# A banked transformer kernel: rows 64 to 127 of X and Y kept one column aside, the bias of normalised rows on ScalarE, orders placed anew

## The chip, the cores and the metric

The kernel runs on one Trainium2 chip, on 8 cores at once. Each core takes two of the sixteen sequences and works alone; no data passes between cores. The metric is the device time of the slowest core in microseconds; the median of the runs shown is 532.82 us (532.5 to 533.0).

## The reference

The input x is 16 sequences of 256 tokens with 128 features. A first layer norm and a causal attention (key size 16) are added to x. Then six layers follow on the layer norm of the result, and their outcome is added too:

```python
def shift_tokens(t):                     # features 64..127 come from the token before
    a, s = jnp.split(t, 2, -1)
    s = jnp.pad(s, ((0, 0), (1, 0), (0, 0)))[:, :-1]
    return jnp.concatenate([a, s], -1)
def attn_layer(x, Wqkv, qs, ksc, Wo):    # 16 heads of 64
    q, k, v = heads(x @ Wqkv)
    q, k = l2norm(q) * qs, l2norm(k) * ksc
    q, k = rotary(q, scale), rotary(k, 1 / scale)
    return local_attention(q, k, v) @ Wo # windows of 32 see themselves and the one before
def ffn_layer(x, g, bln, W1, b1, W2, b2):
    xn = (x - mean) / sqrt(var + 1e-05) * g + bln
    a, gate = jnp.split(xn @ W1 + b1, 2, -1)
    return a * jax.nn.gelu(gate, approximate=False) @ W2 + b2
for i in range(6):
    x = attn_layer(shift_tokens(x), Wqkv[i], q_scale[i], k_scale[i], Wo[i]) + x
    x = ffn_layer(shift_tokens(x), ln_g[i], ln_b[i], W1[i], b1[i], W2[i], b2[i]) + x
```

## The kernel before, in words

**Tiles.** A core's two sequences make four tiles of 128 tokens (two per sequence, `NT` = 4). Over six layers that is 24 units u (`UNITS`); unit u needs the outcome of unit u - 4. Each unit has two groups of 8 heads, n = 2u and 2u + 1 (`CPU` = 2), so a name such as `scores(2u)` means the first group of heads of unit u. X (the stream between layers) and Y (after the attention) hold features on partitions and tokens on columns, with one column of zeros ahead; the token shift is a read of rows 64 to 127 one column to the left of rows 0 to 63, so `shifted` (line 233) gives two halves and what reads it runs twice, on 64 rows each.

**Steps of a unit.** ScalarE copies the shifted rows into `xs_hi` (`split_rows`, line 928), VectorE takes the rest into `xs_lo` (line 662). TensorE makes q, k and v of each group from three products, two of `xs_hi` (`project_high`, lines 365 and 366) and one of `xs_lo` (`project_low`, 372). ScalarE squares q and k (951); VectorE multiplies by cos and sin (`rotate_cos` 690, `rotate_sin` 702), sums the squares (`norms`, 707) and takes the inverse root in nine small steps (`root`, 592 to 603 and 724). GpSimd adds the two rotated parts (`add`, 1105) and multiplies by the root (`norm`, 1117). TensorE transposes q and k (387), ScalarE copies them (`queries`, `keys`), and `scores` (400, 406) follow. VectorE takes the top and subtracts it (747, 754), ScalarE the exponential, VectorE the total (760, 763), GpSimd scales (`scale`, 1109). TensorE transposes the probabilities (`probs_transposed`, 418), ScalarE copies them, `attend` (436) and `out_projection` (448) follow. VectorE adds X and writes Y (`add_attention`, 771). `centred_rows` (459) subtracts the mean over features by a product with a constant matrix, in two halves, the second behind the semaphore of the first. ScalarE squares, TensorE takes the variance (465), VectorE brings it in (740) and its root goes along with that of the heads; `root_rows` (471) spreads it, ScalarE copies it (`root_out`), VectorE multiplies (`normalise`, 779) and adds the bias (`add_bias`, 786). `hidden` (490), Gelu on ScalarE (1012), `gate` (792), `ffn_out` (501) and `add_ffn` (801, writes X) end the unit. After the last layer `finish` transposes X (514) and adds it to the stored tokens (816).

**Weights.** The weights of a layer are split as the rows are, in six chunks: `w_hi` by ScalarE, `w_lo` by GpSimd (1086). Two chunks go with each of the first three units of a layer, for the layer after it (`split_next_weights`); the fourth carries the rotary tables (`tables`, 1096). In layer 0 chunks are also split at the start, and the last layer has no next.

**What sets the order.** Each engine runs its instructions in the order written, and waits where a semaphore says so. The order of each engine is a hand-written list inside `for i in range(...)`: `at(i, lag)` yields unit i - lag, so one turn of the loop holds steps of several units. TensorE, VectorE, ScalarE and GpSimd have a list each (lines 519, 819, 1028 and 1131). SP issues the DMAs that spread v over the windows, loads of weights, and at the end one output DMA per tile behind the add of `finish`.

Of the kernel before, what the change touches and what calls it, by code (L numbers as in the profile page):

```python
# [50 lines left out]
ROOT = 9  # L51
# [66 lines left out]
FREE_Q = UNITS - 3  # L118


def out_units(i, lag):

    k = i - lag
    return [w for w in range(UNITS - NT, UNITS) if k == max(w + 1, FREE_Q)]


def build(nc, a, out):
    with ExitStack() as ctx:
# [68 lines left out]
        for r, room in enumerate(rooms):  # L197
# [16 lines left out]
            wo_done y_done xc_half fsq_ready var_done rb_done r_copied fn_mul fn_ready  # L214
# [82 lines left out]
        def _(pe):  # L297
# [50 lines left out]
            def project_high(n, which):  # L348
# [4 lines left out]
                if which < 2:  # L353
                    wait(pe, (W.rot_q, W.rot_k)[which], 2 * n)
                else:
                    wait(pe, W.v_out, n)
                    wait(pe, gate_done[0], turns["hidden"])
                    wait(pe, W.x_next, turns["out"])
                    turns["v"] += 1
                if n == 0:  # L360
                    pe.wait_ge(W.x_first, 1)
                wait(pe, W.xs_hi_ready, 2 * (u + 1))
# [5 lines left out]
            def project_low(n, which):  # L368

                u, hh = divmod(n, CPU)  # L370
                wait(pe, W.xs_lo_ready, 2 * (u + 1))
# [49 lines left out]
            def attend(n):  # L421
# [3 lines left out]
                if n == 0:  # L425
                    pe.wait_ge(W.x_first, B)
# [13 lines left out]
            def out_projection(u, hh):  # L440
# [3 lines left out]
                if hh == 0:  # L444
                    wait(pe, W.wo_load, 16 * (layer + 1))
                    wait(pe, W.fn_mul, u)
# [26 lines left out]
            def hidden(u, c):  # L473
# [4 lines left out]
                if c == 0:  # L478
                    turns["hidden"] += 1
                    wait(pe, W.v_out, turns["v"])  # L480
                    wait(pe, W.x_next, turns["out"])
# [12 lines left out]
            def ffn_out(u):  # L494

                wait(pe, W.v_out, turns["v"])
                wait(pe, W.x_next, turns["out"])
# [8 lines left out]
            def finish(w):  # L506
# [3 lines left out]
                wait(pe, W.x_next, w + 1)  # L510
# [6 lines left out]
            for i in range(UNITS + 6):  # L517
                for w in out_units(i, 3):
                    finish(w)
                for u in at(i, 1):  # L520
                    project_high(CPU * u + 1, 2)
                    project_low(CPU * u + 1, 2)
                for u in at(i, 0):
                    project_high(CPU * u, 0)
                for u in at(i, 2):
                    probs_transposed(CPU * u + 1)
                for u in at(i, 1):
                    scores(CPU * u)
                for u in at(i, 0):
                    project_low(CPU * u, 0)  # L530
                    if u == 0:
                        first_rows(1)
                for u in at(i, 3):
                    root_rows(u)
                for u in at(i, 0):
                    project_high(CPU * u, 1)
                for u in at(i, 2):
                    attend(CPU * u + 1)
                for u in at(i, 0):
                    project_low(CPU * u, 1)  # L540
                for u in at(i, 1):
                    transposes(CPU * u + 1, 0)
                for u in at(i, 3):
                    hidden(u, 0)
                    hidden(u, 2)
                for u in at(i, 1):
                    transposes(CPU * u + 1, 1)
                for u in at(i, 2):
                    out_projection(u, 0)
                for u in at(i, 1):  # L550
                    scores(CPU * u + 1)
                for u in at(i, 0):
                    project_high(CPU * u + 1, 0)
                for u in at(i, 3):
# [637 lines left out]
```

## Time and profile before

| | |
|---|---|
| median of the runs shown | 532.82 us |
| the profiled execution | 532.64 us |
| its span, first to last instruction | 530.6 us |
| TensorE busy | 467.4 us (88%) |
| VectorE busy | 460.6 us (87%) |
| ScalarE busy | 405.3 us (76%) |
| GpSimd busy | 328.1 us (62%) |
| chain that ended last | VectorE 38%, TensorE 37%, issue 12%, ScalarE 6% |

The span is that of the slowest core; the other seven lie between 527.4 and 530.5 us. Busy shares are over the whole span, with its start (loads, first attention, some 40 us) and its end, where the engines wait for each other. The matmul and the weight load of TensorE are separate rows and overlap. Rows of the timeline give start, duration, engine, line and operation; operations of one engine overlap a little, so the distance from start to start is what one costs.

### The profile page before, as it was taken

To read this page: it belongs to the slowest core of one execution; us is meant where nothing else is said; L and a number is where in the kernel's file an instruction comes from. 1 tells how busy PE (TensorE), PEld (TensorE's weight loads), DVE (VectorE), ACT (ScalarE), POOL (GpSimd) and SP (SyncE) were. 2 spreads that over 40 slices of the span, in tenths; PEclk is the share of its full clock that TensorE was granted. 3 is DMA by queue.
4 is the path that set the end of the run, shared out by engine and by line. 5 is a ranking of instruction groups with operands and counts; after the bars stand their busy time and mean duration, and the time that the engine had idled before them with its cause. 6 is when DMAs were issued, how large, how long until landed. Compare 5 with 4: busy or idle time off the path is not lost.

```text
span 530.6 us, 14664 instructions; the slowest of 8 cores (527.4 to 530.6 us)
## 1 busy us (share of the span) xinstructions
PE 467.4 (88%) x5188; PEld 378.6 (71%) x5188; DVE 460.6 (87%) x1240; ACT 405.3 (76%) x788; POOL 328.1 (62%) x298
## 2 busy tenths in 40 slices
PE   0553788999999999999999999999999999999985
PEld 0231566878878778887877877777787788787873
DVE  0477999899999999999999999999999999999743
ACT  0433666879889878988978988978898797797861
POOL 5133768866766765875866777667687675555500
PEclk9995889999999999999999999999999999999996
DMA  8303110125110044011071001061101221100100
GB/s 222 118 0 120 41 35 8 32 72 175 36 41 17 16 132 147 4 43 31 2 230 51 22 22 31 28 215 41 41 2 32 54 68 32 42 16 17 48 6 10
DMA packets 19891, 30.47 MB, mean 57 GB/s; under 512 B 2286, under 2 KB 12524, under 8 KB 19052
## 3 DMA queue, kind: packets, MB, share of 16 engines
q1 hardware_dynamic: 19676, 27.97, 17.4%
q10 hardware_dynamic: 144, 1.57, 1.1%
q8 instruction: 43, 0.70, 0.6%
q14 instruction: 28, 0.23, 0.1%
HBM read 18.26 MB, written 0.26 MB: 35 GB/s over the span
## 4 chain that ended last, share of the span: by engine, by line
DVE 38%; PE 37%; issue 12%; ACT 6%; POOL 3%; DMA 2%; DVEq 0%; ACTq 0%; POOLq 0%
PE bank L436 6%; DVE xs_lo L667 5%; PE bank L387 5%; PE bank L459 4%; DVE probs L754 4%; PE bank L365 3%; PE bank L372 3%; DVE turned L702 3%; ACT w_hi L883 3%; DVE rotated L690 3%; DVE root_t L594 3%; PE bank L448 2%; DMA x_tok<-in_x 2%; DVE ssq L707 2%; DVE total L760 2%
## 5 line engine op out<-in xcount | busy, mean ns | idle before, releaser
L1117 POOL TENSOR_TENSOR rotated<-rotated,root_y 128x512 f32<-128x512 f32 x96 | 99.4, 1046 | 105.3 <-DVE root_y L603 102.6
L1105 POOL TENSOR_TENSOR rotated<-rotated,turned 128x512 f32<-128x512 f32 x96 | 121.9, 1281 | 39.1 <-DVE turned L702 20.6
L372 PE MATMUL bank<-w_hi,xs_lo 128*128 128x512 f32 x144 | 66.4, 461 | 7.5 <-DVE xs_lo L667 7.5
L365 PE MATMUL bank<-w_lo,xs_hi 128*128 128x512 f32 x144 | 67.3, 468 | 6.1 <-DVE turned L702 4.1
L951 ACT ACTIVATE squares<-bank 128x512 f32<-128x512 f32 x96 | 57.0, 594 | 18.4 <-PE bank L372 17.8
L702 DVE TENSOR_TENSOR turned<-bank,tab 128x512 f32<-128x512 f32 x96 | 65.2, 679 | 3.0 <-ACT squares L951 1.6
L690 DVE TENSOR_TENSOR rotated<-bank,tab 128x512 f32<-128x512 f32 x96 | 65.0, 677 | 0.0
L707 DVE TENSOR_REDUCE ssq<-squares 128x8 f32<-128x512 f32 x96 | 63.0, 677 | 1.1 <-ACT squares L951 0.4
L883 ACT ACTIVATE pt<-bank 64x512 f32<-64x512 f32 x96 | 56.4, 588 | 6.2 <-PE bank L418 3.5
L436 PEld LDWEIGHTS bank<-pt,vring 128*64 128x64 f32 x1536 | 50.9, 137 | 12.6 <-issue 11.8
L406 PEld LDWEIGHTS bank<-k_t,qbd 128*64 128x64 f32 x1536 | 49.4, 139 | 13.3 <-issue 13.3
L366 PE MATMUL bank<-w_hi,xs_hi 128*128 128x512 f32 x144 | 58.1, 403 | 0.0
L436 PE MATMUL bank<-pt,vring 128*64 128x64 f32 x1536 | 57.6, 226 | 0.4 <-ACT pt L883 0.4
L1086 POOL TENSOR_TENSOR w_lo<-raw,w_hi 128x512 fp32r<-128x512 f32 x36 | 45.6, 1289 | 19.7 <-ACT w_hi L883 19.7
L387 PE MATMUL bank<-ident,rotated 128*128 128x128 f32 x384 | 54.5, 274 | 3.6 <-POOL rotated L1117 2.9
L883 ACT ACTIVATE qbd<-bank 64x512 f32<-64x512 f32 x96 | 56.6, 590 | 1.2
L406 PE MATMUL bank<-k_t,qbd 128*64 128x64 f32 (+1 forms) x1536 | 56.1, 227 | 0.0
L1109 POOL TENSOR_TENSOR probs<-probs,total 128x512 f32<-128x512 f32 x48 | 50.2, 1046 | 6.1 <-DVE total L763 6.1
L387 PEld LDWEIGHTS bank<-ident,rotated 128*128 128x128 f32 x384 | 45.0, 140 | 11.4 <-POOL rotated L1117 6.5
L448 PE MATMUL bank<-ot,wo 128*128 128x128 f32 x384 | 50.6, 275 | 0.0
L448 PEld LDWEIGHTS bank<-ot,wo 128*128 128x128 f32 x384 | 48.3, 191 | 1.9
L490 PE MATMUL bank<-f_n,w 128*128 128x128 f32 (+1 forms) x288 | 43.0, 287 | 1.2 <-DVE f_n L786 1.1
(115 smaller groups left out, 930.7 us busy)
## 6 DMA issues: line engine op xcount, KB each, us to landing
vring<-vring SPq DMA_DIRECT2D x48, 192.0 KB, 2.4
raw<-in_wqkv SPq DMA_DIRECT2D x5, 1536.0 KB, 10.4
wo<-in_wo SPq DMA_DIRECT2D x6, 512.0 KB, 5.6
w<-in_w SPq DMA_DIRECT2D x6, 341.0 KB
raw<-in_wqkv ACTq DMA_DIRECT2D x1, 1536.0 KB, 9.7
vring<-vring SPq DMA_DIRECT2D x24, 64.0 KB, 2.2
qks<-in_qks SPq DMA_DIRECT2D x6, 128.0 KB, 2.6
w<-in_w SPq DMA_DIRECT2D x6, 128.0 KB
```

What stands on the lines that cost most here:

```text
L365: mm(dst[:], xh, w_lo[:, buf, cols], start=True, stop=False)
L372: mm((p_q, p_k, p_v)[which][:], xs_lo[:, u % NT, :], w_hi[:, u // NT % 2, chunk_cols(hh * 3 + which)], start=False, stop=True).then_inc((W ...
L387: ins = transpose(bank[:, 128 * hp:128 * hp + 128], rotated[:, n % 2, s, 128 * hp:128 * hp + 128], ident[:])
L406: ins = mm(p_s[64 * p:64 * p + 64, at + skip:at + 2 * WIN], qbd[:, n % 2, hp, w, :, :].rearrange("p e t -> p (e t)"), k_t[:, slot, hp, WIN ...
L436: ins = mm(o[:, :, j, :], vring[:, n % RING_V, j, 128 * hp + DH * k:128 * hp + DH * k + DH], pt[:, n % 2, 2 * quad + j, p, :, WIN * k:WIN ...
L448: ins = mm(p_f[:, 0:TILE], wo[:, layer % 2, PAIRS * hh + k, :], ot[:, (CPU * u + hh) % RING_V, k, :], start=(hh == 0 and k == 0), stop=(hh ...
L690: v.tensor_tensor(rotated[:, n % 2, s, :].rearrange("p (h d) -> p h d", h=HPC), src, cos, ALU.mult).then_inc((W.rot_q, W.rot_k)[s], 1)
L702: v.tensor_tensor(turned[:, n % 2, s, :].rearrange("p (h x f) -> p h x f", h=HPC, x=2), swapped, sin, ALU.mult).then_inc((W.rot_q, W.rot_k ...
L707: v.tensor_reduce(ssq[:, n % 2, HPC * s:HPC * s + HPC], squares[:, n % 2, s, :].rearrange("p (h d) -> p h d", h=HPC), AX.X, ALU.add).then_ ...
L883: return A(dst, src, ACT.Copy)
L1105: gp.tensor_tensor(x, x, turned[:, n % 2, s, :], ALU.add).then_inc((W.add_q, W.add_k)[s], 1)
L1117: gp.tensor_tensor(x, x, root_y[:, n % 2, HPC * s:HPC * s + HPC].unsqueeze(2).to_broadcast([128, HPC, DH]), ALU.mult).then_inc((W.norm_q, ...
```

## The change

X and Y keep rows 64 to 127 one column to the right, so that the shifted read is one slice of all 128 rows; writes of X and Y become two halves instead. The centring product, the copy into `xs_hi` and the difference into `xs_lo` are one instruction each. `normalise` writes back into PSUM, and the bias is added by ScalarE with an Identity that writes `f_n`. The lists of all four engines are placed anew, `finish` among them. The core of the diff:

```diff
         def shifted(src, b, t):
+            return src[:, b, TILE * t:TILE * t + TILE]
+        def halves(b, first, width):
             for lo in (0, 64):
-                off = TILE * t + 1 - lo // 64
-                yield slice(lo, lo + 64), src[lo:lo + 64, b, off:off + TILE]
+                off = first + lo // 64
+                yield slice(lo, lo + 64), slice(off, off + width)
...
             def centred_rows(u):
-                wait(pe, W.y_done, u + 1)
-                for half, (rows, src) in enumerate(shifted(Y, b, t)):
-                    wait(pe, W.xc_half, 2 * u + half)
-                    ins = mm(p_f[:, 128:256], centre[rows, :], src, start=(half == 0), stop=(half == 1))
-                    ins.then_inc(W.xc_half, 1)
+                wait(pe, W.y_done, 2 * u + 2)
+                wait(pe, W.fn_ready, u)
+                mm(p_f[:, 128:256], centre[:], shifted(Y, b, t), start=True, stop=True).then_inc(W.xc_done, 1)
...
             def finish(w):
-                transpose(p_q[:, 128 * k:128 * k + 128], X[:, b, 1 + TILE * t:1 + TILE * t + TILE], ident[:]
-                          ).then_inc(W.fin_tr, 1)
+                for half, (rows, cols) in enumerate(halves(b, TILE * t, TILE)):
+                    wait(pe, W.fin_tr, 2 * k + half)
+                    first = 128 * k + 64 * half
+                    transpose(p_q[:, first:first + 64], X[rows, b, cols], ident[rows, rows]).then_inc(W.fin_tr, 1)
...
 VectorE
             def split_rows(u):
-                for rows, src in shifted(X, b, t):
-                    v.tensor_tensor(xs_lo[rows, u % NT, :], src, xs_hi[rows, u % NT, :].bitcast(F32), ALU.subtract
-                                    ).then_inc(W.xs_lo_ready, 1)
+                v.tensor_tensor(xs_lo[:, u % NT, :], shifted(X, b, t), xs_hi[:, u % NT, :].bitcast(F32), ALU.subtract
+                                ).then_inc(W.xs_lo_ready, 1)
             def add_attention(u):
-                v.tensor_tensor(Y[:, b, cols], p_f[:, 0:TILE], X[:, b, cols], ALU.add).then_inc(W.y_done, 1)
+                for rows, cols in halves(b, TILE * t, TILE):
+                    v.tensor_tensor(Y[rows, b, cols], p_f[rows, 0:TILE], X[rows, b, cols], ALU.add
+                                    ).then_inc(W.y_done, 1)
             def normalise(u):
-                v.scalar_tensor_tensor(f_n[:], p_f[:, 128:256], vecs[:, layer, V_G:V_G + 1], f_r[:],
+                v.scalar_tensor_tensor(p_f[:, 128:256], p_f[:, 128:256], vecs[:, layer, V_G:V_G + 1], f_r[:],
                                        ALU.mult, ALU.mult).then_inc(W.fn_mul, 1)
-            def add_bias(u):
-                v.tensor_scalar(f_n[:], f_n[:], vecs[:, layer, V_B:V_B + 1], None, ALU.add).then_inc(W.fn_ready, 1)
...
 ScalarE
+            def add_bias(u):
+                wait(act, W.fn_mul, u + 1)
+                for c in range(len(FCH)):
+                    wait(act, w1_done[c], u)
+                A(f_n[:], p_f[:, 128:256], ACT.Identity, bias=vecs[:, u // NT, V_B:V_B + 1]).then_inc(W.fn_ready, 1)
```

`add_ffn` writes X in two halves in the same way, and the first rows are copied into X in two halves. `out_projection` now waits for `fn_ready` of the unit before instead of `fn_mul`. The new lists, one turn each, with the lag in brackets (2u and 2u+1 are the head groups, q k v or 0 1 2 what is meant):

```
TensorE: low q 2u+1 [3], probs_transposed 2u [4], out_projection 1 [5], high k 2u+1 [3], ffn_out [6],
  low k 2u+1 [3], transposes k 2u [3], centred_rows [5], attend 2u [4], variance [5], high q 2u [2],
  transposes q 2u [3], high+low v 2u [3], high k, low q, low k 2u [2], probs_transposed 2u+1 [4],
  high+low v 2u+1 [3], scores 2u [3], first_rows(1) [2], root_rows [5], attend 2u+1 [4],
  transposes q, k 2u+1 [3], hidden 0 [5], out_projection 0 [4], hidden 2 [5], scores 2u+1 [3],
  hidden 1 [5], high q 2u+1 [2], finish [8]
VectorE: cos k, sin k 2u+1 [4], split_later_rows [3], norms k, q 2u+1 [4], variance [6], root 2u+1 0..8 [4],
  norms k, q 2u [3], normalise [6], top, centre 2u [4], finish [15], cos k, cos q, sin k 2u [3],
  root 2u 0 [3], sin q 2u [3], total 2u [4], root 2u 1 [3], top 2u+1 [4], gate 0 [6], root 2u 2..8 [3],
  gate 1 [6], centre 2u+1 [4], gate 2 [6], add_attention [5], cos q, sin q 2u+1 [3], add_ffn [6], total 2u+1 [4]
ScalarE: queries, keys 2u+1, exponents 2u [7], gelu 0 2 1 [9], square q 2u+1 [6], probs_out 2u,
  exponents 2u+1 [7], ffn_squares [8], square k 2u+1 [6], split_later_rows [5], keys 2u [6], outputs 2u [7],
  queries, values 2u [6], square q, k 2u [5], probs_out 2u+1 [7], values 2u+1 [6], root_out [8],
  split_next_weights [6], add_bias [8], outputs 2u+1 [7]
GpSimd: norm k 2u+1, tables [17], add k 2u [16], split_next_weights, scale 2u [17], norm k, add q, norm q 2u,
  add q 2u+1 [16], scale 2u+1 [17], add k, norm q 2u+1 [16]
```

## Rows read from the trace of the kernel before

**Rows 1.** Windows, three periods: length, busy (count) PE PEld DVE ACT POOL, clock, DMA.
```profile
115.18:134.08 18.90, 18.34 (x222) 15.15 (x220) 17.86 (x49) 15.73 (x31) 12.52 (x13) 1.00 0.53 166
153.29:172.43 19.14, 18.37 (x221) 15.17 (x219) 18.19 (x48) 16.80 (x33) 13.66 (x13) 1.00 0.09 26
458.58:477.72 19.14, 18.39 (x222) 15.19 (x220) 18.18 (x49) 15.86 (x31) 11.19 (x11) 1.00 0.09 26
```

**Rows 2.** Timeline of TensorE, one period: start, duration, operation, count, wait before.
```profile
307.01 0.51 PE L372 MATMUL bank<-w_hi,xs_lo 128*128 128x512 f32 x1 [0.35 <-DVE xs_lo L667]
307.35 0.39 PE L471 MATMUL bank<-ident,root_y 128*128 128x128 f32 x2
...
311.79 1.06 PE L448 MATMUL bank<-ot,wo 128*128 128x128 f32 x8
312.69 0.38 PE L400 MATMUL bank<-wmask,ident_b 128*128 128x512 bf16 x1
...
314.08 0.50 PE L365 MATMUL bank<-w_lo,xs_hi 128*128 128x512 f32 x1
...
314.64 0.61 PE L490 MATMUL bank<-f_n,w 128*128 128x128 f32 x4
...
318.52 1.03 PE L459 MATMUL bank<-Y,centre 64*128 64x128 f32 x4 [0.35 <-DVE Y L771]
...
320.31 1.03 PE L387 MATMUL bank<-ident,rotated 128*128 128x128 f32 x8
321.27 1.20 PE L436 MATMUL bank<-pt,vring 128*64 128x64 f32 x32
```

**Rows 3.** Timeline of VectorE in the same period.
```profile
308.19 0.34 DVE L779 SCALAR_TENSOR_TENSOR f_n<-bank,vecs,f_r 128x128 f32<-128x128 f32 x1
...
309.18 1.14 DVE L786 TENSOR_SCALAR f_n<-f_n,vecs 128x128 f32<-128x128 f32 x1
...
313.22 0.67 DVE L702 TENSOR_TENSOR turned<-bank,tab 128x512 f32<-128x512 f32 x1
313.82 0.28 DVE L724 TENSOR_SCALAR ssq<-ssq 128x16 f32<-128x16 f32 x1
...
318.18 0.28 DVE L771 TENSOR_TENSOR Y<-bank,X 128x128 f32<-128x128 f32 x1
...
322.82 0.16 DVE L740 TENSOR_SCALAR ssq<-bank 128x1 f32<-128x1 f32 x1 [0.29 <-PE bank L465]
```

**Rows 4.** Timeline of GpSimd in the same period.
```profile
309.19 1.05 POOL L1117 TENSOR_TENSOR rotated<-rotated,root_y 128x512 f32<-128x512 f32 x1
310.19 2.51 POOL L1086 TENSOR_TENSOR w_lo<-raw,w_hi 128x512 fp32r<-128x512 f32 x2
...
315.27 1.04 POOL L1109 TENSOR_TENSOR probs<-probs,total 128x512 f32<-128x512 f32 x1
```

**Rows 5.** Timeline of VectorE while the kernel fills.
```profile
44.77 1.19 DVE L598 SCALAR_TENSOR_TENSOR vring<-vring 128x2 f32<-128x2 f32 x1
...
66.71 1.16 DVE L724 TENSOR_SCALAR ssq<-ssq 128x16 f32<-128x16 f32 x1
```

**Rows 6.** Timeline of GpSimd while the kernel fills.
```profile
43.46 2.48 POOL L1086 TENSOR_TENSOR w_lo<-raw,w_hi 128x512 fp32r<-128x512 f32 x2 [12.19 <-ACT w_hi L883]
```

**Rows 7.** Groups by line and form: busy us, mean ns, idle before.
```profile
L667 DVE TENSOR_TENSOR xs_lo<-X,xs_hi 64x128 fp32r<-64x128 f32 x48 | 29.5, 615 | 1.4 <-ACT xs_hi L883 0.6
```

**Rows 8.** Timeline of VectorE at the end.
```profile
527.44 0.35 DVE L801 SCALAR_TENSOR_TENSOR X<-bank,vecs,Y 128x128 f32<-128x128 f32 x1 [1.31 <-PE bank L501]
528.36 0.29 DVE L816 TENSOR_TENSOR x_tok<-x_tok,bank 128x128 f32<-128x128 f32 x1 [0.57 <-PE bank L514]
```

**Rows 9.** Timeline of ScalarE in the steady period of rows 2.
```profile
307.78 0.28 ACT L883 ACTIVATE f_r<-bank 128x128 f32<-128x128 f32 x1 [1.16 <-PE bank L471]
...
315.28 0.37 ACT L1012 ACTIVATE hid<-bank,vecs 128x128 f32<-128x128 f32 x1 [0.25 <-PE bank L490]
```

**Rows 10.** Timeline of TensorE at the end.
```profile
527.85 0.47 PE L514 MATMUL bank<-ident,X 128*128 128x128 f32 x1 [0.45 <-DVE X L801]
```

More of the change, by code:

```diff
@@ L115, in next_tables, with last_units @@
     return layer + 1 < DEPTH and k == CHUNKS // 2
[L118 to L124, printed above, removed]
+def last_units(i, lag):
+    return [i - lag] if UNITS - NT <= i - lag < UNITS else []
 def build(nc, a, out):
@@ L480, in hidden @@
                     wait(pe, W.v_out, turns["v"])
-                    wait(pe, W.x_next, turns["out"])
+                    wait(pe, W.x_next, 2 * turns["out"])
                 elif c == 1:
@@ L496, in ffn_out @@
                 wait(pe, W.v_out, turns["v"])
-                wait(pe, W.x_next, turns["out"])
+                wait(pe, W.x_next, 2 * turns["out"])
                 turns["out"] += 1
@@ new lines, in _ @@
+            for i in range(UNITS + 11):
+                for u in at(i, 3):
+                    project_low(CPU * u + 1, 0)
+                for u in at(i, 4):
+                    probs_transposed(CPU * u)
+                for u in at(i, 5):
+                    out_projection(u, 1)
+                for u in at(i, 3):
+                    project_high(CPU * u + 1, 1)
+                for u in at(i, 6):
+                    ffn_out(u)
+                for u in at(i, 3):
+                    project_low(CPU * u + 1, 1)
+                    transposes(CPU * u, 1)
+                for u in at(i, 5):
+                    centred_rows(u)
+                for u in at(i, 4):
+                    attend(CPU * u)
+                for u in at(i, 5):
+                    variance(u)
+                for u in at(i, 2):
+                    project_high(CPU * u, 0)
+                for u in at(i, 3):
+                    transposes(CPU * u, 0)
+                    project_high(CPU * u, 2)
+                    project_low(CPU * u, 2)
+                for u in at(i, 2):
+                    project_high(CPU * u, 1)
+                    project_low(CPU * u, 0)
+                    project_low(CPU * u, 1)
+                for u in at(i, 4):
+                    probs_transposed(CPU * u + 1)
+                for u in at(i, 3):
@@ L521, in _ @@
                     project_high(CPU * u + 1, 2)
                     project_low(CPU * u + 1, 2)
-                for u in at(i, 0):
-                    project_high(CPU * u, 0)
+                    scores(CPU * u)
                 for u in at(i, 2):
[L526 to L530, printed above, removed]
                     if u == 0:
                         first_rows(1)
+                for u in at(i, 5):
+                    root_rows(u)
@@ L533, in _ @@
+                for u in at(i, 4):
+                    attend(CPU * u + 1)
                 for u in at(i, 3):
-                    root_rows(u)
-                for u in at(i, 0):
-                    project_high(CPU * u, 1)
-                for u in at(i, 2):
[L538 to L552, printed above, removed]
-                    project_high(CPU * u + 1, 0)
-                for u in at(i, 3):
-                    hidden(u, 1)
-                for u in at(i, 0):
-                    project_low(CPU * u + 1, 0)
-                    project_high(CPU * u + 1, 1)
@@ L574, in _ @@
-                for u in at(i, 1):
-                    attend(CPU * u)
-                for u in at(i, 2):
-                    variance(u)
+                    transposes(CPU * u + 1, 0)
+                    transposes(CPU * u + 1, 1)
+                for u in at(i, 5):
+                    hidden(u, 0)
+                for u in at(i, 4):
+                    out_projection(u, 0)
+                for u in at(i, 5):
+                    hidden(u, 2)
+                for u in at(i, 3):
+                    scores(CPU * u + 1)
@@ L578, in _ @@
+                for u in at(i, 5):
+                    hidden(u, 1)
+                for u in at(i, 2):
+                    project_high(CPU * u + 1, 0)
+                for u in last_units(i, 8):
+                    finish(u)
         @block.vector
```

241 lines of the change are left out of this document (109 added, 132 removed).

## The prediction, made before the change was timed

> **What bounds the kernel now.** I read the windows of one tile's period first. From 115 to 497 us the trace repeats twenty periods; three of them stand in [rows 1]: 18.90 us (a period that carries the rotary tables; five of the twenty are so) and 19.14 us (the others, the second row with a split of the next layer's weights, the third, in the last layer, without). TensorE is busy 18.3 to 18.4 us of each and VectorE 17.9 to 18.2, ScalarE at most 16.8. So two engines are full, and what remains of their idle time must be looked for in the order of time. On TensorE [rows 2] I find two waits of 0.35 us, for `xs_lo` and for `Y`, and the centring product, which takes 1.03 us because its second half waits on the semaphore of its first. On VectorE [rows 3] I find one wait, 0.29 us for the variance, and operations longer than their size explains: the bias of the normalised rows takes 1.14 us for 128 columns, the product before it of the same size 0.34. It starts at 309.18 and ends at 310.32, when GpSimd's operation of 309.19 to 310.24 [rows 4] is over. The same is seen where the kernel fills: a step on two columns takes 1.19 us from 44.77 to 45.96 [rows 5], and GpSimd's pair of `w_lo` ends at 45.94 [rows 6]; a root step on 16 columns takes 1.16 [rows 5]. So a VectorE operation that reads only SBUF is held until the GpSimd operation under way ends. Reads of PSUM (cos, sin, top, centre) and the reduces are not.
>
> **VectorE.** Removed per tile: the bias, 1.14 less the 0.07 by which an operation overlaps the next (a sin of 0.67 us starts 0.60 before its follower [rows 3]), 1.06; and the pair of splits (615 ns each in the mean, 1.23 for both [rows 7]). The one split that takes their place costs 0.28 when free (the duration of `Y`, as wide [rows 3]) and up to a GpSimd operation, 1.05 [rows 4], when held. Added: a second half of `Y` and of `X`. An operation on 64 rows is no shorter than on 128, so the second halves cost the durations of now, 0.28 for `Y` [rows 3] and 0.35 for `X` [rows 8], less an overlap of 0.07 to 0.1 each: 0.45 for both. The period's VectorE work is then 19.14 - 0.29 (wait) - 1.06 - 1.23 + 0.28 + 0.45 = 17.3 us without any hold.
>
> **TensorE.** Four half products (two passes each) become two: 1.03 us falls to about 0.25, a quarter of the 0.90 that four such products take from start to start (311.79 to 312.69 [rows 2]). Packed, its period is 19.14 - 0.35 - 0.35 - 0.78 = 17.7 us. ScalarE: one copy fewer, one Identity more, bounded by the plain copy of `f_r` at 0.28 below and the Gelu with a bias at 0.37 above [rows 9]; nothing in sum, and ScalarE has over 2 us of room. The Identity stands ahead of the exponentials, in their table, so no table load is added.
>
> **The orders.** The edits alone would thus give some 17.7 to 18.2 us. But the new order of GpSimd puts the split of the next layer's weights between `add(2u,1)` and `scale` of the tile ahead, and TensorE's new order asks for that `scale` earlier (`probs_transposed(2u)` now comes before `out_projection(u,1)` and not behind it). I follow the loop that closes in one period. From the end of `scores(2u)`: `root_rows` 0.39 [rows 2] and the copy of `f_r` 0.28 [rows 9], 0.76 with the handovers, `normalise` 0.38, top 0.67, centre, two cos and sin of the next tile 0.6 each with 0.67 for the last, together 4.35 us [rows 3]; then GpSimd: add 1.24, as a `w_lo` of the same size, two `w_lo` 2.5, scale 1.04, with handovers of 0.05 to 0.1 together 4.85 us [rows 4]; then TensorE from `probs_transposed(2u)` to the end of the next `scores(2u)`: four transposes 0.48 (half of 320.31 to 321.27), out projection 0.90, high products 0.56 (314.08 to 314.64), `ffn_out` 0.65 (six passes against the out projection's eight), low 0.34 (307.01 to 307.35), transposes 0.48, centring 0.25, attend 1.15, variance 0.25, high 0.5, transposes 0.48, the value products 0.85, high 0.5, two lows 0.55, transposes 0.48, values 0.85, scores 1.45 (1.39 from 312.69 to 314.08 and the last end) [rows 2]: 10.7 us; the same section as packed period less the work outside it (17.7 - 7.0 for `root_rows`, attend, transposes, three `hidden`, out projection, scores, one high and one low product) gives 10.7 too, and with the shorter steps of products that follow each other 10.4. Sum 19.6 to 19.95 us in a period with a weight split. That is more than the 19.14 of now, in which `w_lo` stands ahead of both adds, at 310.19, and `scale` is done at 316.31 [rows 4], before TensorE comes to its transposes.
>
> VectorE comes to the same. Step 1 of the root of head group 0 now meets the first `w_lo` (held 0.9 us), steps 2 and 3 meet the second and `scale` (held 1.0 together), and the split meets `scale` of group 1 (0.3 to 0.5). 17.3 + 2.3 = 19.6. I take 19.7 for a period with weights. Without them the loop is 2.5 us shorter (17.1 to 17.4) and TensorE's own 17.7, VectorE's 17.3 plus 0.2 and 0.5 of holds: 18.0, bounded by 17.5 (no hold) and 18.4. There are 12 periods with weights among the twenty (three tiles of each of layers 1 to 4; those of layer 0 lie in the fill) and 8 without. New: 12 x 19.7 + 8 x 18.0 = 380.4 us; now: 5 x 18.90 + 15 x 19.14 = 381.6. The steady part gives 1.2 us.
>
> **Fill, drain and tail.** Fill (before 115 us): the first key products no longer wait for `first_rows(1)`, so the first root starts earlier; then GpSimd's queue of add, norm, add, add holds the steps of the second root, by up to 1.16 us each as in [rows 5], and it ends about when it does now. Three weight periods follow there, with the feed-forward steps partly missing. I take +0.5, bounds -1.5 and +3. Drain: three centring products without their wait, against one more handover from VectorE to ScalarE for the bias: -0.7, bounds -2 and 0. Tail: VectorE's `finish` stands at lag 15, nine turns behind `add_ffn`, so all four come after the last `X`, and `finish(21)` to `finish(23)` on TensorE each wait for the one before on VectorE. Now only the last follows the last `X`: transpose 0.47, add 0.29 [rows 8, 10]. Each of the three links will be two 64-row transposes, the second behind the first's semaphore (0.75 to 0.9), an add 0.29 and 0.1 of handovers: 1.15 to 1.3, so 3 x 1.2 + 0.29 for `finish(20)` + 0.26 for the second half of `X` - 0.86 now = +3.3 us, bounds +2.5 and +4. SP's four output DMAs are issued one after another behind these; the last still follows the last add, as now.
>
> Sum against the profiled execution (532.64 us, span 530.6 and 2.0 around it): -1.2 + 0.5 - 0.7 + 3.3 = +1.9, so 534.5; the median of the runs shown is 532.82, 0.2 above, so 534.7 us.
>
> **The rivals.**
> (a) Holds vanish. If VectorE's steps fall between GpSimd's operations, periods are bounded by the loop and by TensorE: 12 x 19.6 + 8 x 17.6 = 376.0, 5.6 us less than now, with the same ends (+3.1): 532.8 - 5.6 + 3.1 = 530.3 us; with the fill and the drain at their lower bounds 527. For it: most root steps stand clear of GpSimd's work in the order, as it waits for their end. Against: step 1 is queued just when `w_lo` runs, and 1.14 and 1.19 us [rows 3, 5] show what that costs.
> (b) The split of the weights is hidden after all, all twenty periods at 18.0: 360, 21.6 less, +3.1: 514.3 us. Only if a wait of the loop above is not real; each link is a wait or an order of the program.
> (c) On the slow side: step 0 of the root of group 0 follows the sin on which `add(2u,1)` waits. If GpSimd gets there first, the step is held for the whole add, 1.16 us as in [rows 5] where it is 0.28 in the steady period [rows 3]. In weight periods most of it is hidden (the steps behind wait for `w_lo` anyway, +0.2), in the others VectorE is the bound and it costs 1.0: 12 x 19.9 + 8 x 19.0 = 390.8, 9.2 above now, +3.1: 545.1 us. The point from which it decides: VectorE issues its step 0.60 us after the sin's start, GpSimd wakes 0.67 + 0.08 after it; 0.15 us of lead. The Trainium skill (SBUF — State Buffer, section Who interferes with whom) says that whichever of the two issues first has the shared pair of ports for its whole instruction. By that rule the step of VectorE goes first and the add waits 0.1 us, so (c) would not happen by this and the time stays that of the forecast; no row here shows a VectorE operation ahead of a GpSimd one by so little, so (c) keeps a chance.
>
> **How the numbers follow.** Forecast 0.45 (532 to 538), (a) 0.26 (527 to 532), (b) 0.06, (c) 0.23. The measurement can tell 0.2%, 1.1 us, from no change: 531.8 to 533.9 is the same. The forecast gives 0.30 slower, 0.10 same, 0.05 faster; (a) gives 0.23 faster and 0.03 same, (b) 0.06 faster, (c) 0.23 slower: faster 0.34, same 0.13, slower 0.53. The bounds of the terms (weight periods 19.6 to 20.1, others 17.5 to 18.4, ends) span 525 to 547; with (a) and (c) inside and (b) left out the range is 525 to 545.5.
>
> **What would show it.** Right: periods that alternate between about 19.7 (three of four, layers 0 to 4) and 18.0, the last layer's at 18.0; TensorE idle before `probs_transposed` with `scale` as releaser, 1 to 2 us in weight periods only; a root step (L592) of about 1 us in them; the centring line at 24 products with no wait on itself; three links of 1.2 us after the last `X`. Wrong: periods all alike near 18 mean (b); root step 0 (L724) above 1 us in every period means (c); no idle time before `probs_transposed` means that the loop is shorter than I summed. The forecast is wrong above all if the share between weight and other periods is not what sets the sum.

## The result, and the profile after

The changed kernel takes 545.25 us (median; 543.16 to 548.61), against 532.71 for the kernel before on the same chip: ratio 1.024, 95% interval [1.019, 1.030]. The forecast was 534.7. The profiled execution took 545.97 us, with a span of 544.2, so its trace has 13.6 us more span than that of before (530.6).

Windows of one core, four stretches (length, busy and count of PE, PEld, DVE, ACT, POOL, clock, DMA share, GB/s): two periods in which the next layer's weights are split, one without, and the end.

```profile
133.91:153.62 19.71, 17.18 (x211) 14.63 (x212) 18.90 (x50) 16.72 (x33) 13.65 (x12) 1.00 0.10 28
250.81:272.09 21.28, 18.86 (x215) 16.51 (x216) 19.05 (x49) 16.65 (x33) 13.72 (x12) 0.92 0.07 20
349.38:367.28 17.90, 17.39 (x211) 14.67 (x212) 17.02 (x50) 16.03 (x31) 12.61 (x12) 1.00 0.54 178
500.60:544.20 43.60, 30.52 (x291) 25.45 (x291) 19.36 (x66) 18.48 (x36) 5.22 (x5) 0.77 0.07 19
```

They answer to [rows 1]. A period now starts at its `xs_lo`. Of the twelve weight periods eight take 19.68 to 19.72 us (19.7 was forecast) or, for one, 20.07; the other four take 20.2 to 21.3, and these are the ones with a granted clock of 0.92 instead of 1.00, in the mean of the period. The eight without weights take 17.7 to 18.1 (forecast 18.0).

Timeline of TensorE in the period from 309.94 (start, duration, line, operation, count, idle before and releaser), answering to [rows 2]:

```profile
313.67 0.49 PE L469 MATMUL bank<-ident,root_y 128*128 128x128 f32 x2
...
320.47 0.39 PE L372 MATMUL bank<-w_hi,xs_lo 128*128 128x512 f32 x1
322.85 0.66 PE L418 MATMUL bank<-ident,probs 128*128 128x128 f32 x4 [1.99 <-POOL probs L1114]
...
326.04 0.39 PE L458 MATMUL bank<-Y,centre 128*128 128x128 f32 x2
```

VectorE, answering to [rows 3]:

```profile
317.89 0.16 DVE L724 TENSOR_SCALAR ssq<-ssq 128x16 f32<-128x16 f32 x1
...
319.39 1.21 DVE L593 TENSOR_SCALAR root_y<-ssq 128x16 int32<-128x16 int32 x1
...
321.37 0.45 DVE L595 TENSOR_TENSOR root_t<-root_y 128x16 f32<-128x16 f32 x1
321.86 0.97 DVE L597 SCALAR_TENSOR_TENSOR root_t<-root_t,ssq 128x16 f32<-128x16 f32 x1
```

GpSimd, answering to [rows 4]:

```profile
318.05 1.28 POOL L1110 TENSOR_TENSOR rotated<-rotated,turned 128x512 f32<-128x512 f32 x1 [2.53 <-DVE turned L702]
319.29 2.50 POOL L1091 TENSOR_TENSOR w_lo<-raw,w_hi 128x512 fp32r<-128x512 f32 x2
321.75 1.04 POOL L1114 TENSOR_TENSOR probs<-probs,total 128x512 f32<-128x512 f32 x1
```

The centring is two records with no wait on itself, as forecast. `probs_transposed` waits 1.99 us for `scale`, which ends at 322.79 behind the two `w_lo`. From the end of `scores(2u)`, at 313.74, to `probs_transposed` it is 9.1 us (4.35 + 4.85 = 9.2 forecast), and from there to the end of the next scores 10.6 (10.7 forecast). On VectorE three root steps are held until GpSimd's operation ends, 1.21, 0.45 and 0.97 us where a free one takes 0.17: 2.1 us in all. Between 135 and 440 us VectorE waits for another engine eight times only, 4.2 us in all, and never in a period of 19.7.

Step 0 of the root (L724) begins 0.16 us ahead of GpSimd's add and takes 0.16 us, so rival (c) did not occur. By the Trainium skill (SBUF — State Buffer, section Who interferes with whom) whoever issues first has the shared pair of ports for its whole instruction; the row agrees, with the step at 317.89 unslowed and the add at 318.05. It does not show that the add was made to wait, since the prediction has the add 0.15 us behind the step by itself.

What the periods do not explain is the clock. The same two lines in a period whose clock falls:

```profile
264.47 1.11 PE L418 MATMUL bank<-ident,probs 128*128 128x128 f32 x4 [1.81 <-POOL probs L1114]
265.38 1.92 PE L448 MATMUL bank<-ot,wo 128*128 128x128 f32 x8
```

Four transposes take 1.11 us instead of 0.66 and the out projection 1.92 instead of 1.06, right after TensorE sat idle for 1.8 us: most of it ran at 1.2 GHz and not at 2.4. The trace of before shows 1.00 from 115 to 497 us.

Divided by the ends of VectorE's roots (L603 before, L604 now; root (t,1) is that of the second head group of tile t), the 13.6 us are:

| Stretch | before | after | difference | forecast |
|---|---|---|---|---|
| fill: root (0,1) at 60.58 / 59.48 to root (3,1) at 114.96 / 119.47; the start is 1.1 earlier | 54.4 | 60.0 | +4.5 up to the end | +0.5 |
| twenty periods, to root (23,1) at 496.64 / 503.50 | 381.7 | 384.0 | +2.35 | -1.2 |
| drain, to the last `X` at 527.44 / 536.57 | 30.8 | 33.1 | +2.3 | -0.7 |
| tail, to the end of the last add at 528.65 / 541.19 | 1.2 | 4.6 | +3.4 | +3.3 |
| to the end of the span | 1.95 | 3.0 | +1.05 | 0 |

TensorE in the drain of the changed kernel, and then the two lines of before that answer to its last two:

```profile
516.24 0.66 PE L418 MATMUL bank<-ident,probs 128*128 128x128 f32 x4 [1.40 <-POOL probs L1114]
517.96 0.80 PE L469 MATMUL bank<-ident,root_y 128*128 128x128 f32 x2 [1.06 <-DVE root_y L604]
518.69 2.03 PE L436 MATMUL bank<-pt,vring 128*64 128x64 f32 x32
```

```profile
510.87 0.49 PE L471 MATMUL bank<-ident,root_y 128*128 128x128 f32 x2 [1.42 <-DVE root_y L603]
511.29 1.20 PE L436 MATMUL bank<-pt,vring 128*64 128x64 f32 x32
```

Timeline of VectorE and of SyncE at the end, answering to [rows 8]:

```profile
536.57 0.73 DVE L794 SCALAR_TENSOR_TENSOR X<-bank,vecs,Y 64x128 f32<-64x128 f32 x2 [1.29 <-PE bank L499]
537.34 0.29 DVE L809 TENSOR_TENSOR x_tok<-x_tok,bank 128x128 f32<-128x128 f32 x1
538.52 0.29 DVE L809 TENSOR_TENSOR x_tok<-x_tok,bank 128x128 f32<-128x128 f32 x1 [0.90 <-PE bank L515]
...
540.90 0.29 DVE L809 TENSOR_TENSOR x_tok<-x_tok,bank 128x128 f32<-128x128 f32 x1 [0.90 <-PE bank L515]
```

```profile
537.65 3.90 SPq L293 DMA_DIRECT2D out<-x_tok  x4
```

Three links of 1.19 us, as forecast (1.2). All four output transfers are issued in them, to 541.55; before, only the last one stood there.

### The profile page after: what moved, and what is told of

Read it like the earlier page. It is cut to its first block and busy times, and to the rows that moved or that the text cites. A ratio compares the mean times of both kernels' runs of the same rounds, so it can differ in the third digit from the quotient of the medians.

```text
span 544.2 us, 14531 instructions; the slowest of 8 cores (537.6 to 544.2 us)
## 1 busy us (share of the span) xinstructions
PE 452.1 (83%) x5097; PEld 377.7 (69%) x5144; DVE 469.6 (86%) x1240; ACT 407.2 (75%) x790; POOL 329.2 (60%) x298
## 5 line engine op out<-in xcount | busy, mean ns | idle before, releaser
L365 PE MATMUL bank<-w_lo,xs_hi 128*128 128x512 f32 x144 | 71.6, 497 | 6.1 <-DVE turned L702 3.0
L945 ACT ACTIVATE squares<-bank 128x512 f32<-128x512 f32 x96 | 54.5, 596 | 17.8 <-PE bank L372 17.8
L707 DVE TENSOR_REDUCE ssq<-squares 128x8 f32<-128x512 f32 x96 | 61.1, 677 | 0.7 <-ACT squares L945 0.7
L436 PE MATMUL bank<-pt,vring 128*64 128x64 f32 x1536 | 59.5, 231 | 0.7 <-ACT X L877 0.7
L387 PE MATMUL bank<-ident,rotated 128*128 128x128 f32 x384 | 57.1, 282 | 3.1 <-POOL rotated L1122 3.1
L418 PE MATMUL bank<-ident,probs 128*128 128x128 f32 x192 | 31.4, 288 | 32.0 <-POOL probs L1114 31.6
L436 PEld LDWEIGHTS bank<-pt,vring 128*64 128x64 f32 x1536 | 52.8, 141 | 6.8 <-issue 1.5
L1091 POOL TENSOR_TENSOR w_lo<-raw,w_hi 128x512 fp32r<-128x512 f32 x36 | 45.4, 1285 | 18.2 <-ACT w_hi L877 18.2
L372 PE MATMUL bank<-w_hi,xs_lo 128*128 128x512 f32 x144 | 55.8, 415 | 0.0
L448 PE MATMUL bank<-ot,wo 128*128 128x128 f32 x384 | 55.1, 290 | 0.0
L418 PEld LDWEIGHTS bank<-ident,probs 128*128 128x128 f32 x192 | 22.4, 144 | 45.5 <-POOL probs L1114 42.3
```

Source lines behind the costliest of these rows:

```text
L365: mm(dst[:], xh, w_lo[:, buf, cols], start=True, stop=False)
L372: mm((p_q, p_k, p_v)[which][:], xs_lo[:, u % NT, :], w_hi[:, u // NT % 2, chunk_cols(hh * 3 + which)], start=False, stop=True).then_inc((W ...
L387: ins = transpose(bank[:, 128 * hp:128 * hp + 128], rotated[:, n % 2, s, 128 * hp:128 * hp + 128], ident[:])
L436: ins = mm(o[:, :, j, :], vring[:, n % RING_V, j, 128 * hp + DH * k:128 * hp + DH * k + DH], pt[:, n % 2, 2 * quad + j, p, :, WIN * k:WIN ...
L707: v.tensor_reduce(ssq[:, n % 2, HPC * s:HPC * s + HPC], squares[:, n % 2, s, :].rearrange("p (h d) -> p h d", h=HPC), AX.X, ALU.add).then_ ...
```

## The experiments

"Weight periods" are those that split the next layer's weights. A VectorE operation is called held when it lasts until a GpSimd operation ends, and free when it takes its own time. Periods are read from one profiled execution of each kernel.

**1. The split of the weights moved out of the loop.**

```diff
+                for u in at(i, 17):
+                    split_next_weights(u)
                 for u in at(i, 16):
                     add(CPU * u, 1)
                 for u in at(i, 17):
-                    split_next_weights(u)
                     scale(CPU * u)
```

> The changed kernel, with GpSimd's split of the next layer's weights one place earlier: ahead of add(2u,1), where GpSimd waits 2.5 us for VectorE, and not between that add and scale(2u). Theory A (the loop scores, root_rows, normalise, cos and sin, add, w_lo, scale, probs_transposed closes in 19.7 us only because w_lo lies in it, and TensorE's wait of 2 us in it lets the granted clock fall): the twelve periods of 19.7 to 21.3 us become 18.0 to 18.3, the clock stays 1.00 there, no wait of 2 us before probs_transposed; 516 to 520 us in all. Theory B (VectorE's small steps held by GpSimd set the period, wherever w_lo stands): the steps meet other GpSimd operations, periods stay above 19 us, 535 us or more.

511.45 us, ratio to before 0.960 [0.958, 0.962]. The periods take 17.7 to 17.9 us, the last one 18.1, at clock 1.00. Theory B (held wherever `w_lo` stands) is refuted. The clock and the missing wait are as in A, whose periods (18.0 to 18.3) are 0.1 above those measured; the total is 4.5 us below its range, and the fill, which ends 6.5 us earlier, is not in what A lists. GpSimd and VectorE in one of the periods:

```profile
293.64 2.51 POOL L1091 TENSOR_TENSOR w_lo<-raw,w_hi 128x512 fp32r<-128x512 f32 x2
296.20 1.28 POOL L1110 TENSOR_TENSOR rotated<-rotated,turned 128x512 f32<-128x512 f32 x1
```

```profile
293.64 0.69 DVE L754 TENSOR_TENSOR probs<-bank,top 128x512 f32<-128x512 f32 x1
294.25 1.28 DVE L690 TENSOR_TENSOR rotated<-bank,tab 128x512 f32<-128x512 f32 x2
...
297.55 0.17 DVE L593 TENSOR_SCALAR root_y<-ssq 128x16 int32<-128x16 int32 x1
```

The pair of `w_lo` now fills GpSimd's idle time (2.5 us before the add, above) and lies beside VectorE's reads of PSUM, none of which is longer for it. So one position in GpSimd's order costs the whole loss and more: 33.8 us, of which 12 x 1.8 = 22 are the periods, about 5 the clock in them and 6.5 the fill. This run cannot tell the loop through `scale` from the holds on VectorE, since it takes `w_lo` out of both; experiments 5 to 7 do.

**2. The clock: TensorE kept busy in the wait.** Eight identity products ahead of the wait for `scale`, in weight periods.

```diff
+                wait(pe, W.qbd_out, 2 * turns["q"])
+                if n % CPU == 0 and next_chunks(n // CPU):
+                    for j in range(8):
+                        mm(p_a[:, 0:128], ident[:], ident[:], start=True, stop=True)
                 wait(pe, W.scaled, n + 1)
-                wait(pe, W.qbd_out, 2 * turns["q"])
```

> The changed kernel, with eight products of the identity with itself (2 us, into the bank that the transposes of the probabilities overwrite) queued on TensorE before its wait for scale(2u), in periods with a weight split only. Nothing is faster by itself. Theory A (TensorE's idle 2 us lets the granted clock fall afterwards): clock 1.00 in the steady windows, all twelve weight periods at 19.7 us, 5 us less there and 1 to 3 us less in the fill: 538 to 541 us. Theory C (the clock falls for the load of the chip or at random): still two to four periods of 20.2 to 21.3 us per profile and 545 us or more, since TensorE now does more.

539.31 us, ratio 1.0125 [1.010, 1.015]: added work that computes nothing takes 5.9 us off, as theory A has it. All twelve weight periods are 19.71 to 19.73 long; windows as above:

```profile
211.62:231.33 19.71, 19.47 (x229) 16.57 (x228) 18.89 (x49) 16.70 (x33) 13.63 (x12) 1.00 0.10 29
231.33:251.05 19.72, 19.44 (x229) 16.57 (x228) 18.92 (x49) 16.71 (x33) 13.66 (x13) 1.00 0.10 29
```

The fill stretch of the table falls from 60.0 to 59.0 us, so the clock is 1.0 of its excess. The 59.0 that are left are three weight periods of 19.7 each.

**3. The edits with the orders of before.** The functions of the change; all orders as they were, and ScalarE's list with one entry more, which is the part shown.

```diff
                     square(CPU * u, 0)
+                for u in at(i, 4):
+                    add_bias(u)
```

> The edits of the change (one centring product, one split on each of ScalarE and VectorE, bias on ScalarE behind square(2u,0), halves of X and Y) with the four orders of the kernel before. By the sums of the prediction VectorE has 17.3 us of work and TensorE 17.7, w_lo stands where nothing waits: periods of 17.7 to 18.5 us, 510 to 520 us. Rival: the old orders were fitted to the old waits, another wait takes the place of the removed ones and periods stay near 18.8: 526 us or more.

530.68 us, ratio 0.996 [0.995, 0.997]: the rival is right, and the sums (510 to 520) are refuted. TensorE behind the centring:

```profile
315.94 0.49 PE L462 MATMUL bank<-Y,centre 128*128 128x128 f32 x2 [0.21 <-DVE Y L774]
317.46 0.47 PE L369 MATMUL bank<-w_lo,xs_hi 128*128 128x512 f32 x1 [1.03 <-issue]
```

The centring is short, and the next product, whose bank needs the second half of `X` (done at 317.25), stands for 1.03 us. VectorE has less work but stands idle more, 17.0 us between 133 and 455 us against 4.9 before. Periods are 19.1 and 18.7 (19.14 and 18.90 before): the edits alone bring almost nothing, since other waits take the place of the ones removed.

**4. The orders with the functions of before.** Two half products, two splits, the bias on VectorE; the new orders. The part shown is VectorE's list.

```diff
                 for u in at(i, 6):
                     normalise(u)
+                    add_bias(u)
```

> The functions of the kernel before (two half products, two splits, the bias on VectorE behind the product) with the orders of the changed one. Loop theory: the loop of 19.7 us gets the longer centring (+0.78) and the bias on VectorE (+0.3 free to +1.06 held), so weight periods 20.8 to 21.5 us and the others, by VectorE, 18.9 to 19.3: 12 x 21.1 + 8 x 19.1 = 406 us for the twenty, 38 above the 368 (12 x 19.7 + 8 x 17.9 less nothing for the clock, 380) ... that is 26 above the changed kernel's 380: 565 to 575 us. Rival (the new orders alone cost no more than the weight split, +0.6 us in twelve periods): 540 to 545 us.

600.21 us, ratio 1.130 [1.126, 1.135]: 25 us above the range of 565 to 575, and far from the rival's. Five of the twelve weight periods, at clock 1.00, take 21.5 to 21.75 (20.8 to 21.5 were expected); the other seven take 23.2 to 24.6, and all seven have a clock of 0.86 or 0.93 in place of 1.00. The fill is 8.5 us longer than that of the changed kernel. Timeline of VectorE:

```profile
342.24 1.83 DVE L664 TENSOR_TENSOR xs_lo<-X,xs_hi 64x128 fp32r<-64x128 f32 x2
...
348.84 0.73 DVE L783 TENSOR_SCALAR f_n<-f_n,vecs 128x128 f32<-128x128 f32 x1
...
354.11 1.21 DVE L589 TENSOR_SCALAR root_y<-ssq 128x16 int32<-128x16 int32 x1
```

So under the new orders the edits are worth 55 us, what the clock adds included, and under the old ones 2. Neither half can be judged without the other.

**5. One of the two `w_lo` moved.** `split_next_weights` divided: its first chunk stands where experiment 1 put both, the second stays.

```diff
-                for c in next_chunks(u):
+                for c in next_chunks(u)[k:k + 1]:
```

> The first chunk's w_lo stays ahead of add(2u,1), as in the run with both ahead; only the second stays between add(2u,1) and scale. Loop theory (the period is the loop from scores to scores, in which each w_lo of 1.24 us lies once): weight periods 19.71 - 1.24 = 18.5 us, the others 17.9, TensorE's wait before probs_transposed about 0.6 us instead of 1.9. Taking both out of the loop cut 1.8 us of period and gave 33.8 us in all; 1.24 of 1.8 gives 23, so about 522 us, 518 to 527. Rival (VectorE's holds set the period: 17.3 us of work and the holds; step 1 of the root is free again, steps 2 and 3 and the split still meet w_lo and scale): weight periods 19.0 to 19.4, 532 to 538 us.

525.73 us, ratio 0.988 [0.986, 0.990]; weight periods 18.70 us. The loop was expected to give 18.5, the holds 19.0 to 19.4, so the period lies between the two; the total lies in the range of the loop theory (518 to 527). By the expectations alone the run speaks for the loop. VectorE:

```profile
308.45 1.20 DVE L593 TENSOR_SCALAR root_y<-ssq 128x16 int32<-128x16 int32 x1
...
310.43 0.22 DVE L595 TENSOR_TENSOR root_t<-root_y 128x16 f32<-128x16 f32 x1
```

Here only 1.03 + 0.05 us are held. 18.70 less these is 17.6; 19.71 less the 2.1 of the changed kernel is 17.6 too, and VectorE waits for nothing in either period. That pointed to VectorE all the same, and made the next two runs the deciding ones.

**6. `probs_transposed` later on TensorE.** GpSimd and VectorE untouched.

```diff
-                for u in at(i, 4):
-                    probs_transposed(CPU * u)
                 for u in at(i, 5):
                     out_projection(u, 1)
                 for u in at(i, 3):
                     project_high(CPU * u + 1, 1)
+                for u in at(i, 4):
+                    probs_transposed(CPU * u)
```

> All edits and GpSimd's order as in the changed kernel; on TensorE alone probs_transposed(2u) stands behind out_projection(u,1) and the high key product, as before the change. Loop theory: 0.90 + 0.28 us of TensorE's work leave the loop, GpSimd's w_lo stay where they are: weight periods 19.71 - 1.2 = 18.5 us, about 522 us, 518 to 527. Rival (the holds of VectorE by w_lo set the period, 17.3 + 2.3 us): weight periods stay at 19.6 to 19.7 and the time at 543 to 546 us.

551.68 us, ratio 1.037 [1.035, 1.039]; weight periods 19.70 to 19.72 in six of the twelve and 20.2 to 20.9 in the others: the rival is right for the shortest period, and the loop theory (18.5) is refuted. The total is above both ranges (the rival's was 543 to 546). TensorE, then VectorE:

```profile
327.06 0.66 PE L418 MATMUL bank<-ident,probs 128*128 128x128 f32 x4 [0.63 <-POOL probs L1114]
327.55 0.39 PE L499 MATMUL bank<-hid,w 128*128 128x128 f32 x2
328.40 0.49 PE L499 MATMUL bank<-hid,w 128*128 128x128 f32 x2 [0.46 <-DVE hid L785]
```

```profile
323.60 1.20 DVE L593 TENSOR_SCALAR root_y<-ssq 128x16 int32<-128x16 int32 x1
...
326.07 0.97 DVE L597 SCALAR_TENSOR_TENSOR root_t<-root_t,ssq 128x16 f32<-128x16 f32 x1
```

1.2 us of TensorE's work left the loop through `scale`, and the wait only changed its name: `ffn_out` now waits for VectorE's `hid`, which is queued behind the root steps that `w_lo` and `scale` hold. Why this run is another 6 us slower than the changed kernel stays open in part. Its periods in the last layer are 18.4, not 17.9, and in the two of 20.9 VectorE waits for ScalarE's copy `f_r`: 0.81 us at 182.18.

**7. `scale` ahead of the two `w_lo`.**

```diff
-                    split_next_weights(u)
                     scale(CPU * u)
+                    split_next_weights(u)
```

> On GpSimd scale(2u) goes ahead of the two w_lo instead of behind them; all else as in the changed kernel. scale is then done 2.5 us earlier and probs_transposed waits for nothing, but the same three GpSimd operations still stand in one row from the add on, and VectorE's root steps still meet them. Theory now (after the run in which moving probs_transposed alone changed nothing): VectorE is full with 17.3 us of work and 2.3 us of holds, so weight periods stay at 19.5 to 19.8 us; TensorE's idle time is spread over several short waits instead of one of 2 us, so its clock falls less: 538 to 545 us. Rival (the loop through scale alone set the period): weight periods 17.9 to 18.2 us, 512 to 518 us.

549.53 us, ratio 1.033 [1.031, 1.034]; weight periods 19.76 to 19.90. TensorE and VectorE:

```profile
324.77 0.64 PE L418 MATMUL bank<-ident,probs 128*128 128x128 f32 x4
...
328.34 0.49 PE L499 MATMUL bank<-hid,w 128*128 128x128 f32 x2 [1.35 <-DVE hid L785]
```

```profile
324.76 1.20 DVE L597 SCALAR_TENSOR_TENSOR root_t<-root_t,ssq 128x16 f32<-128x16 f32 x1
326.00 1.20 DVE L599 SCALAR_TENSOR_TENSOR root_y<-root_t,root_y 128x16 f32<-128x16 f32 x1
```

`scale` is early, `probs_transposed` waits for nothing, and the period stays. The two `w_lo` now hold two other root steps for the same 2.1 us. The rival, that the loop through `scale` alone sets the period, is refuted. The total missed its range (538 to 545): the periods that follow the weight periods of a layer take 18.9 here, as VectorE waits 0.80 us in them for ScalarE's copy `f_r`, and the fill is 2.1 us longer, which was not expected.

**8. `finish` spread over the drain.** On TensorE, then on VectorE (behind `softmax_centre`):

```diff
-                for u in last_units(i, 8):
+                for u in last_units(i, 7):
                     finish(u)
...
-                for u in last_units(i, 15):
+                for u in last_units(i, 8):
                     finish(u)
```

> The changed kernel, with finish one turn earlier on TensorE (lag 7) and seven turns earlier on VectorE (lag 8), so that only the last two adds follow the last X. If the three chained links after the last X are a plain addition at the end: two links of 1.19 us go, and the last output DMA no longer meets the ones before it (3.0 us after the last add against 1.9): 2.4 to 3.5 us less, 542 to 543 us. If something else ends last anyway: no change.

545.53 us, ratio 1.024 [1.022, 1.027]: no gain, where 542 to 543 was expected of a plain addition. VectorE:

```profile
536.06 0.29 DVE L809 TENSOR_TENSOR x_tok<-x_tok,bank 128x128 f32<-128x128 f32 x1 [4.14 <-PE bank L515]
536.26 0.86 DVE L785 SCALAR_TENSOR_TENSOR hid<-bank,vecs,hid 128x128 f32<-128x128 f32 x3
```

Two links left the tail, but an add that waits for its transpose stands ahead of the three `hid`, on which the last `X` hangs, and the drain is 1.6 us longer (34.6 against 33.1).

**9. Experiment 1 with `finish` behind everything else of its turn.** On both engines; on TensorE behind `variance`, on VectorE as the last entry of its list. The lines shown go into both lists, and the entries at lags 8 and 15 go out.

```diff
+                for u in last_units(i, 7):
+                    finish(u)
```

> w_lo ahead of add(2u,1), and finish() at lag 7 on both engines, on TensorE behind variance and on VectorE at the end of the turn, so that only the last one or two follow the last X and none stands ahead of a gate on which another engine waits. Theory (each link behind the last X costs 1.2 us): two to three links fewer, 2.4 to 3.5 us less than with w_lo early alone: 508 to 509 us. Rival (the links move into the drain, where they hold up gates as at lag 8 behind centre): no gain, 511 to 512 us.

510.35 us, ratio 0.959 [0.957, 0.961], 1.1 us less than experiment 1: between the two expectations. Its intervals and those of experiment 1 overlap. The tail is 2.4 us shorter than in experiment 1 and the drain 0.7 longer. TensorE in the drain is still slow:

```profile
485.72 2.03 PE L436 MATMUL bank<-pt,vring 128*64 128x64 f32 x32
487.68 1.22 PE L488 MATMUL bank<-f_n,w 128*128 128x128 f32 x4
488.70 1.86 PE L448 MATMUL bank<-ot,wo 128*128 128x128 f32 x8
```

**10. TensorE kept busy in the drain.** As 9, with identity products ahead of three waits (8 before the last `probs_transposed`, 8 and 18 before the last two `root_rows`, as here).

```diff
+                if u >= UNITS - 2:
+                    wait(pe, W.rot_k, 2 * CLOCKS)
+                    wait(pe, W.sq_k, CLOCKS)
+                    for j in range(8 if u == UNITS - 2 else 18):
+                        mm(p_k[:, 0:128], ident[:], ident[:], start=True, stop=True)
                 wait(pe, root_step[1], ROOT * (u + 3))
```

> The version with w_lo early and finish at lag 7, and identity products (8, 8 and 18 of 128 columns) on TensorE in the last three long waits of the drain: before the last probs_transposed and before the last two root_rows. Theory (the attention and out projection after those waits take 2.03 and 1.86 us instead of 1.20 and 1.06 because the granted clock fell while TensorE idled, and the last feed-forward 2.93 instead of 1.9): they fall back to 1.2 and 1.1, some 1.6 to 2.5 us of the end come back, 508 to 509 us. Rival (the clock doesn't follow these waits, or what is behind is hidden by ScalarE's Gelu): 510 to 511 us.

508.45 us, ratio 0.956 [0.954, 0.958], the fastest version of this study.

```profile
486.33 1.20 PE L439 MATMUL bank<-pt,vring 128*64 128x64 f32 x32
487.56 0.71 PE L496 MATMUL bank<-f_n,w 128*128 128x128 f32 x4
488.11 1.06 PE L451 MATMUL bank<-ot,wo 128*128 128x128 f32 x8
```

The clock of the last 40 us is 0.99 against 0.79, and from root (23,1) to the last `X` it is 32.2 us against 33.4. The medians are 1.9 us apart, the spans 1.8, and the intervals of the ratio just touch, so the gain is likely rather than certain; the durations of the products differ clearly.

## Why the prediction was wrong, by its steps

The sign was right and the size was not: +12.5 us measured (ratio 1.024), +1.9 forecast. The range, 525 to 545.5, held the time by 0.25 us only, and by way of rival (c), which did not happen: that the time came out at the 545.1 of (c) is chance. The forecast's own range was 532 to 538.

- **Removals.** The centring product and the bias leave their engines as summed, and the `xs_lo` is free at 0.28 us in every steady period, so the hold of 0.3 to 0.5 that was put on it did not occur. "The edits alone would thus give some 17.7 to 18.2 us" is wrong: experiment 3 gives 18.7 and 19.1. The forecast's sum does not use it.
- **Weight periods 19.7, others 18.0:** both right, for periods at full clock. Two paths were summed, the loop through `scale` (19.6 to 19.95) and VectorE with its holds (17.3 + 2.3). Experiments 6 and 7 show that VectorE's is the bound by itself: without TensorE's wait for `scale` the period stays. Its parts are 17.6 + 2.1, so a sum of work 0.3 too small and one of holds 0.2 too large cancel, which is luck. Whether the loop alone would also keep 19.7 was not tried.
- **Rivals.** (a) fell: three steps are held in each weight period. (b) fell in the changed kernel, where the wait is real, but experiment 1, with one line moved, came near its 514 us. (c) fell, by 0.16 us.
- **The twenty periods, -1.2, measured +2.35: a term was missing.** The prediction named the idle 1 to 2 us of TensorE as a sign and gave it no cost beyond its length. The clock fell behind it in four of twelve periods, 0.5 to 1.6 us each. Experiment 2 shows it: with the wait filled all twelve are at 19.72, the twenty take 379.5 us (380.4 was forecast, 384.0 measured), and the kernel is 5.9 us faster.
- **The fill, +0.5 (to +3), measured +4.5: the step that failed is "Three weight periods follow there, with the feed-forward steps partly missing", priced at +0.5.** They are not shortened by what is missing: from root (0,1) on they take 3 x 19.7 and 1.0 for the clock, 60.0 against 54.4 before. The step ahead of it, that the second root "ends about when it does now", erred the other way: root (0,1) ends 1.1 us earlier. With `w_lo` early the same stretch takes 53.2.
- **The drain, -0.7 (to 0), measured +2.3: the order was left out of it.** With the edits alone the stretch is 0.24 shorter (30.56), so the term that was summed was a third of its size, and the sign comes from the order: `probs_transposed` waits 1.40 us for `scale` at 516.24, `root_rows` 1.06 at 517.96, and the attention behind these takes 2.03 us where the one of before took 1.20, though it followed a wait too. Experiment 10 takes 1.2 us off such a drain (32.2 against the 33.4 of experiment 9) by holding the clock; the 1.4 us by which 32.2 is above the 30.8 of before are not the clock's, and which wait of the new orders they belong to stays open.
- **The tail, +3.3, measured +3.4:** right, three links of 1.19. Behind it 1.05 us more to the end of the span, put at 0: four output transfers are issued in 3.9 us and land in 2.0 us in the median, against 1.5 before. The closeness of the four does not explain it: in experiment 2 they are issued in the same 3.90 us, and the span ends 1.95 us behind the last add, as before. The cause stays open.

In sum, by the profiled executions: 4.0 us missing in the fill, 3.5 in the steady part, 3.0 in the drain, 1.0 behind the tail.

## What to carry to other kernels

Where VectorE is full, count the GpSimd operations that stand beside its operations on SBUF alone, and put the movable ones beside its reads of PSUM: here one line in GpSimd's order was worth 34 us of 545. Two paths that come to the same length must both be cut, so test them apart before pricing either, and price a wait of TensorE by what runs slower behind it, not only by its length. Price fill and drain with the new order's waits too, as rounds of the same loop.

## What the runs showed of the hardware

Of TensorE's waits of about 2 us some lower the granted clock and some don't: in one trace 1.99 us (322.85) left it at full speed and 1.81 us (264.47) was followed by products at half. With products on the identity put into the wait the clock stayed at 1.00 in all twelve periods. A held VectorE operation ends with the GpSimd operation under way, whatever its own size: steps of 0.17 us took 1.20 in five of the kernels, and consecutive `w_lo` hold one step each, while a `centre`, `cos` or `sin` beside the same `w_lo` keeps its 0.68 us.
